# A fill on GpSimd behind every eight gathers of a graph layer

## The edit

Gathers of a block are issued in groups of eight, and behind each full group GpSimd fills a scratch of 128x960 float32 elements with zeros. Nothing reads the scratch. Ahead of each fill GpSimd waits for the fill before it and raises `pool_turns`. The last block (5 gathers) and the first three blocks have no fill.

```diff
+        pause = sb("pause", [P, 960])
...
+        paused = sem("paused")
...
             def gather(source, j, tiles):
-                for t in range(tiles):
+                for t in tiles:
                     pool.indirect_dma_start(slot_rows(j)[:, t, :], None, source, bass.IndirectOffsetOnAxis(index[0:EDGES, j, t:t + 1], 0))\
                         .then_inc(gathered[j][t // PAIR], 16)
...
-                gather(table, j, TILES_LAST if isinstance(b, int) and b == LAST else TILES_B)
+                for q in range(pairs_of(b)):
+                    gather(table, j, range(q * PAIR, q * PAIR + tiles_of(b, q)))
+                    if last_one(b):
+                        continue
+
+                    need(pool, paused, (b - EARLY) * PAIRS + q)
+                    pool.sem_inc(pool_turns, 1)
+                    pool.memset(pause[:, :], 0.0).then_inc(paused, 1)
...
             for j in range(EARLY):
-                gather(x, j, TILES_B)
+                gather(x, j, range(TILES_B))
```

## The program it belongs to

```python
h = jnp.maximum(_layernorm(x, axis=-1), 0.0)
m_in = jnp.concatenate([h[src], edge_attr], axis=1)          # per edge
messages = jax.nn.relu(m_in @ msg_w1 + msg_b1) @ msg_w2 + msg_b2
aggregated = jax.ops.segment_sum(messages, dst, num_segments=12500)
u_in = jnp.concatenate([h, aggregated], axis=1)              # per node
out = x + jax.nn.relu(u_in @ upd_w1 + upd_b1) @ upd_w2 + upd_b2
```

## Baseline

| what | value |
| --- | --- |
| time, median of 3 runs | 3937.86 us (3936.12 to 3937.99) |
| time of the profiled execution | 3936.6 us |
| its span | 3934.9 us |
| GpSimd (POOL) busy | 2953.0 us, 75% |
| TensorE (PE) busy | 2402.7 us, 61% |
| VectorE (DVE) busy | 1447.3 us, 37% |
| ScalarE (ACT) busy | 537.3 us, 14% |
| mean granted TensorE clock | 0.586 of full speed |

### Profiler output for the unedited kernel

How to read it: one execution, slowest core, us unless ns; L and a number is a source line. 1 busy time by engine, 2 the same in 40 slices (tenths; PEclk the granted TensorE clock), 3 DMA queues, 4 the chain that set the end, 5 groups by cost and what they waited for, 6 DMA issues and landing times.

```text
span 3934.9 us, 38382 instructions
## 1 busy us (share of the span) xinstructions
PE 2402.7 (61%) x13796; PEld 2161.2 (55%) x13796; DVE 1447.3 (37%) x1591; ACT 537.3 (14%) x629; POOL 2953.0 (75%) x3133
## 2 busy tenths in 40 slices
PE   6699555565555555555555565555565555656656
PEld 4578555555555555555555555555555555556555
DVE  6438333333333333333333333333333333344433
ACT  6212111011111111111101111110111111111111
POOL 7777777777777777777777777777777777777776
PEclk9559555555555555555555555555655555566555
DMA  8223222222222222222222222222222222333322
GB/s 228 79 70 127 77 82 81 78 78 85 77 78 79 84 78 77 86 78 78 79 84 77 78 85 78 77 78 85 78 78 85 78 78 78 101 114 109 112 82 71
DMA packets 154738, 342.63 MB, mean 87 GB/s; under 512 B 73895, under 2 KB 74919, under 8 KB 154187
## 3 DMA queue, kind: packets, MB, share of 16 engines
q0 software_dynamic: 100000, 205.00, 18.0%
q1 hardware_dynamic: 46165, 121.97, 9.6%
q10 hardware_dynamic: 8406, 13.14, 1.0%
HBM read 327.06 MB, written 12.81 MB: 86 GB/s over the span
## 4 chain that ended last, share of the span: by engine, by line
POOL 73%; issue 24%; DMA 1%; PE 1%; ACT 0%; DVE 0%; ACTq 0%; POOLq 0%; SPq 0%; DVEq 0%
POOL x_all L391 37%; POOL rows L391 36%; DMA x_all<-in_x 1%; ACT h_space L685 0%; PE seg L514 0%; DMA table<-rows 0%; DMA b_upd_col<-in_b_upd 0%; ACTq L685 0%; PE spare L564 0%; PE seg L438 0%; DVE h_space L1012 0%; POOLq L402 0%; POOLq L302 0%; DVE rows L863 0%; SPq L317 0%
## 5 line engine op out<-in xcount | busy, mean ns | idle before, releaser
L391 POOL DMA_INDIRECT x_all<-table,index x1536 | 1449.2, 944 | 468.1 <-issue 468.1
L391 POOL DMA_INDIRECT rows<-table,index x1517 | 1434.6, 946 | 471.9 <-issue 462.0
L468 PE MATMUL pre<-w_attr_sb,attrs 64*128 64x128 f32 x6250 | 810.6, 422 | 1420.7 <-DVE x_all L958 726.0
L468 PEld LDWEIGHTS pre<-w_attr_sb,attrs 64*128 64x128 f32 x6250 | 682.4, 309 | 1507.8 <-DVE x_all L958 746.2
L958 DVE TENSOR_TENSOR x_all<-pre,x_all 128x1024 f32<-128x1024 f32 x192 | 234.5, 1223 | 1123.6 <-DMA x_all<-table,index 1119.2
L514 PEld LDWEIGHTS seg<-space,rows 128*128 128x128 f32 x3178 | 604.0, 289 | 37.9 <-issue 24.0
L514 PE MATMUL seg<-space,rows 128*128 128x80 f32 x3178 | 620.4, 377 | 3.9 <-ACT rows L723 3.9
L958 DVE TENSOR_TENSOR rows<-pre,rows 128x1024 f32<-128x1024 f32 (+1 forms) x190 | 231.6, 1221 | 1046.2 <-DMA rows<-table,index 1040.9
L514 PEld LDWEIGHTS seg<-space,x_all 128*128 128x128 f32 x3072 | 591.7, 292 | 34.5 <-issue 26.0
L514 PE MATMUL seg<-space,x_all 128*128 128x80 f32 x3072 | 608.6, 381 | 0.0
L1012 DVE TENSOR_REDUCE h_space<-space 128x240 f32<-128x1920 f32 x130 | 439.9, 3384 | 0.0
(11 more groups left out here) (78 smaller groups left out, 590.3 us busy)
## 6 DMA issues: line engine op xcount, KB each, us to landing
attrs<-in_attr SPq DMA_DIRECT2D x130, 768.0 KB
x_all<-table,index POOLq DMA_INDIRECT x1536, 2.5
rows<-table,index POOLq DMA_INDIRECT x1517, 2.5
table<-rows SPq DMA_DIRECT2D x25, 224.0 KB
h_space<-in_x ACTq DMA_DIRECT2D x13, 224.0 KB
out<-h_space ACTq DMA_DIRECT2D x13, 224.0 KB
x_all<-in_x ACTq DMA_DIRECT2D x12, 224.0 KB
out<-x_all ACTq DMA_DIRECT2D x12, 224.0 KB
```

The source lines that it names most:

```text
L391: pool.indirect_dma_start(slot_rows(j)[:, t, :], None, source, bass.IndirectOffsetOnAxis(index[0:EDGES, j, t:t + 1], 0))\
L468: return pe.matmul(columns(j, q, PAIR)[:, t * D:(t + 1) * D], attrs[half * K_ATTR:(half + 1) * K_ATTR, j % 2, start:start + EDGES], w_attr ...
```

## Timing with the edit

The kernel now needs 7.6% more time.

With the fills the kernel takes 4234.36 us (4233.67 to 4236.25), before it 3936.99 us (3935.18 to 3938.94), medians of eight executions each. The ratio is 1.0756, with a 95% interval of 1.0745 to 1.0768: 297.4 us more, or 297.4 / 381 = 0.781 us for each fill. The profiled execution took 4233.36 us, its span is 4231.3 us.

What follows compares the result with a forecast made beforehand. The prediction took GpSimd, issuing one indirect gather after another, to bound the kernel. 381 fills at 0.93 us add 354 us to 3938 us, giving 4292 us, 8 times in 10 between 4170 and 4400 us.

Steps and rivals of the forecast that it cites:

- all that is added to GpSimd on the path to the end: GpSimd's chain that ends last: everything the change adds lands on it, nothing is taken away; 3938 us becomes 4292 us.
- about 35 us behind the last gather: End of the kernel, behind the last gather: a tail of about 35 us that stays as it is.
- 381 fills were counted: Table gathers: 3,053 are 127 full blocks of 24 and one of 5, so 127 x 3 = 381 fills.
- 0.93 us for one: One fill of 960 elements on GpSimd: 93 ns for one element plus 959 x 0.87 ns, 0.93 us.
- the 0.30 us between gathers as a fixed price: GpSimd's idle time between gathers: paid once per gather as before, so each fill adds its full 0.93 us, 354 us.
- the whole 0.30 us hidden: Gap between gathers: the fill runs in it, hiding 0.30 us of itself; 4177 us; no separate chance given.
- a second gap of 0.30 us for each fill: GpSimd around each fill: the fill brings another gap of 0.30 us; 4406 us; no separate chance given.
- a gather slower by 0.2 us behind a fill: Gather following other work: 1.14 us instead of 0.94, 0.2 us more per fill; 4368 us; no separate chance given.
- the queue's work is free: Ahead of each fill: the wait and increment should cost nothing, as the gap is no longer at a new block.
- a pace set by the instruction queue: Gathers' 1.25 us pace: set by the queue, the fill running beside the next gather; stays 3938 us; within 0.2%: 3%.

## Looking back

### Why the prediction was right, and where it was off

**The main cause.** GpSimd issues the 3,053 table gathers one behind the other and sets the kernel's time; a fill of 128x960 zeros is work of the same engine, takes 0.917 us, and only 0.13 us of that fits into the gap between two gathers. 381 fills at 0.917 + 0.17 - 0.30 = 0.787 us, the idle time being 0.17 us behind a fill and 0.30 us behind a gather, make 300 us; by the distance from gather to gather across a fill, 2.021 us for 1.249, it is 294 us; 297.4 us were measured (3936.99 to 4234.36 us). With the same waits and increments but no fill the kernel took 3939.34 us, no more than before (3940.25 us in those rounds). With half the elements it took 4086.89 us (one execution), 146.6 us more, and with one element 3940.01 us, so the cost follows the fill's length.

**What bounds the kernel.** The prediction put all that is added to GpSimd on the path to the end, since its work and issue time made 73% and 24% of the chain of waits. Right, for 379 of the 381 fills: after the change the shares are 75% and 22%. It also kept a tail of "about 35 us behind the last gather". That is the stretch behind the last gather on the chain, and it stayed (35.2 us before, 35.7 after), but 13 more gathers run beside it, and in the changed kernel the last two fills; the last gather of all ends 18.0 and 17.0 us before the end. The slip is worth under 2 us.

**The count and the time of a fill.** 381 fills were counted and there are 381. The prediction had 0.93 us for one, worked out from single fills of 1 and 128 elements (93 and 204 ns); it is 0.917. That is 5 us in the sum. The two parts were off in opposite ways: in the running kernel one element costs 118 ns, not 93, and each further one 0.83 ns ((917 - 118) / 959), not 0.87.

**The gap, the term that was mis-sized.** The prediction took the 0.30 us between gathers as a fixed price, paid once as before, with nothing of the fill hidden in it: 354 us and 4292 us. The gap ahead of the gather behind a fill is 0.17 us, so 381 x 0.13 = 50 us are hidden, which with the 5 us of the fill's size explains 55 of the 58 us between 4292 and 4234. Its other case, the whole 0.30 us hidden and 4177 us, was as far off on the other side. The two cases that added something didn't occur: a second gap of 0.30 us for each fill (4406 us), and a gather slower by 0.2 us behind a fill as the first gather of all is (4368 us). The gather behind a fill takes 0.95 us, not 1.14. The timeline of before couldn't tell these apart: no GpSimd instruction but a gather stood behind a gather there. A block's start, with its waits and increments, showed only that the queue's work is free, and this was borne out by the run without fills.

**The free part belongs to every gather.** With a fill of one element (0.118 us) behind each gather, 3048 of them, gathers still start 1.251 us apart for 1.248. That run took 3971.51 us for 3943.95. Its profiled execution is 35 us longer than that of the kernel before; 28 us of this are 12 stalls of about 2.5 us, one at the start of each loop round but the first, and 7 us are all that shows of the fills' 360 us of busy time.

**The way to no change.** The prediction gave 3% to a pace set by the instruction queue, with the fill running beside the next gather. It didn't come: past about 0.13 us each element of a fill costs 0.82 ns of the kernel's time, about its own duration (0.84 ns).

### What to carry to other kernels

When the engine that is filled to the end gets more work, the price is that work's own time less what fits into the gaps it already has; how much fits is read from the record behind a different instruction, not from the gap's length. Here a GpSimd instruction of 0.12 us behind each gather costs almost nothing, and what goes beyond 0.13 us costs its full length. Waits on semaphores that have long been met and increments were free beside gathers of 0.94 us (3939.34 us with 381 more of them, 3940.25 without). A chain that leaves an engine before its last instruction leaves the added work behind that point free, two fills here.

### What was not expected of the hardware

- The gap of 0.30 us between two gathers is not shortened by an instruction of 0.118 us in it, but 0.12 to 0.13 us of it can be used by one: 0.19 us idle behind a fill of 0.118 us, 0.17 us behind fills of 0.516 and 0.917 us.
- Two fills in a row overlap in the records by 0.08 us: 0.517 us each, but 0.44 us from start to start.
- The first fill or gather in a kernel is a poor price list: one element took 93 ns at the start and 118 ns behind a gather; the first gather took 1.14 us, later ones 0.94.
- With a fill behind every gather the profile shows 94 instruction packets between 500 and 3400 us, for 1 in the kernel before, and each loop round but the first begins with a stall of 2.43 to 2.76 us.
